# Two-layer graph attention kernel: the sum of the scaled rows and the turned residual moves from VectorE to TensorE

### What is the reference?

```python
def gat_conv(x, src, dst, edge_attr, W, att_src, att_dst, W_edge, att_edge, bias):
    ...
    s = jax.ops.segment_sum(alpha, dst, n)
    alpha = alpha / (s[dst] + 1e-16)
    out = jax.ops.segment_sum(alpha[:, :, None] * h[src], dst, n)
    return out.reshape(n, H) + bias
...
h = jnp.clip(jax.nn.relu(layer_norm(h, pn_w, pn_b)), -10.0, 10.0)
...
g = gat_conv(h, src, dst, tw, g1_w, ...) + h
g = jax.nn.elu(layer_norm(jnp.clip(g, -10.0, 10.0), n1_w, n1_b))
g2 = gat_conv(g, src, dst, tw, g2_w, ...) + g
return jax.nn.elu(layer_norm(jnp.clip(g2, -10.0, 10.0), n2_w, n2_b))
...
x = x + _L1_gnn_ref(h, edge_weight, ...)
```

### What does the change do?

TensorE's `residual` gets a second batch of matmuls: with the identity as the first operand it adds the scaled rows of `nodes[1]` to the turned residual in PSUM. The first matmul of the bank alone carries the start flag. VectorE's second add goes away and its clip reads PSUM. The semaphore `summed` is counted twice in each group, once behind the first sum and once behind the scaling. The root steps, the last steps of the group three before, and `bend` of the group two before now all stand ahead of the wait for TensorE; for the groups past the end, `bend` stays where it was.

```diff
--- before.py
+++ after.py
@@ -1101,9 +1101,12 @@
                 mm.then_inc(S("y"), 1)
 
             def residual(l, g):
-                pe.wait_ge(S("summed"), l * NG + g + 1)
+                pe.wait_ge(S("summed"), 2 * (l * NG + g) + 1)
                 for j in range(min(4, NB - 4 * g)):
-                    mm = pe.matmul(bank(g)[:, j * P:(j + 1) * P], nodes[0][:, 4 * g + j, :], ident[:, :], start=True, stop=True)
+                    pe.matmul(bank(g)[:, j * P:(j + 1) * P], nodes[0][:, 4 * g + j, :], ident[:, :], start=(j == 0), stop=True, skip_group_check=True)
+                pe.wait_ge(S("summed"), 2 * (l * NG + g) + 2)
+                for j in range(min(4, NB - 4 * g)):
+                    mm = pe.matmul(bank(g)[:, j * P:(j + 1) * P], ident[:, :], nodes[1][:, 4 * g + j, :], start=False, stop=True, skip_group_check=True)
                 mm.then_inc(S("resid"), 1)
 
             def normed_T(k, g):
@@ -1393,23 +1396,20 @@
                             run(last, 1)
                             run(root, 1)
                             c.wait(m1)
-                            v.wait_ge(S("summed"), l * NG + i + 1)
-                            m2 = did(v.tensor_tensor(r, r, bc(inv[:, blocks, :], 3, [P, n, H, C]), ALU.mult))
-                            run(root, 1)
+                            v.wait_ge(S("summed"), 2 * (l * NG + i) + 1)
+                            v.tensor_tensor(r, r, bc(inv[:, blocks, :], 3, [P, n, H, C]), ALU.mult).then_inc(S("summed"), 1)
+                            run(root, 2)
                             run(last, 2)
-                            run(root, 1)
+                            run(root)
+                            run(last)
+                            if i >= 2:
+                                bend(k, i - 2)
                             v.wait_ge(S("resid"), l * NG + i + 1)
-                            c.wait(m2)
-                            m2 = did(v.tensor_tensor(m, m, got, ALU.add))
-                            run(root, 1)
-                            run(last, 1)
-                            run(root, 1)
-                            c.wait(m2)
-                            m4 = did(v.tensor_scalar(m, m, -10.0, 10.0, ALU.max, ALU.min))
+                            m4 = did(v.tensor_scalar(m, got, -10.0, 10.0, ALU.max, ALU.min))
                             run(root, 1)
                             run(last, 1)
                     run(last)
-                    if 2 <= i < NG + 2:
+                    if 2 <= i < NG + 2 and not (k > 0 and i < NG):
                         bend(k, i - 2)
                     if i < NG:
                         c.wait(m4)
```

### What did one profiled run look like?

How to read it: one execution, slowest core, us unless ns; L and a number is a source line. 1 busy time by engine, 2 the same in 40 slices (tenths; PEclk the granted TensorE clock), 3 DMA queues, 4 the chain that set the end, 5 groups by cost and what they waited for, 6 DMA issues and landing times.

```text
span 2143.4 us, 33705 instructions
## 1 busy us (share of the span) xinstructions
PE 1481.6 (69%) x9666; PEld 1108.6 (52%) x9667; DVE 1392.9 (65%) x3911; ACT 686.4 (32%) x1017; POOL 1410.1 (66%) x1497
## 2 busy tenths in 40 slices
PE   5978878878886895656740787865656605888654
PEld 2644433434332894555630777754555504777653
DVE  5835434334344988569987677746689877777557
ACT  2323333333333862357731100000477602000004
POOL 1357777777774700477777777777577777777772
PEclk9999989999998996666555999986556557999975
DMA  4986555555557762045552422221355524222211
GB/s 119 366 294 201 171 163 152 167 160 159 167 150 207 261 216 73 8 144 143 142 127 64 145 53 52 54 53 26 94 145 140 146 74 149 77 53 54 54 41 31
DMA packets 155816, 273.10 MB, mean 127 GB/s; under 512 B 31497, under 2 KB 99874, under 8 KB 147135
## 3 DMA queue, kind: packets, MB, share of 16 engines
q1 hardware_dynamic: 100658, 153.38, 22.5%
q0 software_dynamic: 53344, 114.46, 20.1%
q10 hardware_dynamic: 1722, 4.07, 0.8%
HBM read 194.33 MB, written 77.45 MB: 127 GB/s over the span
## 4 chain that ended last, share of the span: by engine, by line
POOL 50%; PE 18%; issue 18%; DMA 7%; DVE 5%; ACT 2%; SPq 1%; POOLq 0%; DVEq 0%; ACTq 0%
POOL ring L629 37%; POOL ring L566 10%; PE ps L1059 5%; DMA ring<-kv_table,idx 2%; DMA v_spill<-ring 2%; PE ps L933 2%; PE ps L1002 1%; PE ps L973 1%; PE ps L962 1%; POOL al L636 1%; PE ps L894 1%; POOL ncol L606 1%; PE ps L1122 1%; PE ps L936 1%; DMA ring<-rate_d 1%
## 5 line engine op out<-in xcount | busy, mean ns | idle before, releaser
L629 POOL DMA_INDIRECT ring<-row_table,srcT x832 | 803.5, 966 | 253.6 <-issue 253.6
L1044 PE MATMUL ps<-ring,wk 128*128 128x128 f32 x3328 | 451.4, 292 | 162.9 <-DVE wk L1921 152.1
L1044 PEld LDWEIGHTS ps<-ring,wk 128*128 128x128 f32 x3328 | 413.0, 200 | 201.1 <-issue 200.3
L566 POOL DMA_INDIRECT ring<-kv_table,idx x416 | 394.4, 948 | 128.8 <-issue 122.4
L1921 DVE TENSOR_SCALAR wk<-iota,relbT 128x256 f32<-128x256 f32 x832 | 276.7, 379 | 154.2 <-PE ps L1044 152.5
L1162 PE MATMUL ps<-A,oh 128*128 128x100 bf16 x2496 | 209.3, 271 | 121.3 <-ACT oh L817 101.5
L1162 PEld LDWEIGHTS ps<-A,oh 128*128 128x128 bf16 x2496 | 189.0, 135 | 141.4 <-issue 108.4
L1681 DVE COPY ring<-ps 8x512 f32<-8x512 f32 x103 | 69.9, 679 | 243.7 <-PE ps L962 243.7
L1847 DVE TENSOR_REDUCE weights<-wk 128x800 f32 (+1 forms) x104 | 163.9, 1576 | 0.1
L1002 PEld LDWEIGHTS ps<-ring 128*128 128x128 f32 x832 | 109.6, 205 | 100.7 <-issue 100.7
L842 ACT ACTIVATE ps<-weights 128x512 f32<-128x512 f32 (+1 forms) x8 | 4.1, 515 | 478.7 <-DVE ring L1910 478.7
(11 more groups left out here) (315 smaller groups left out, 2091.2 us busy)
## 6 DMA issues: line engine op xcount, KB each, us to landing
v_spill<-ring SPq DMA_DIRECT2D x26, 1024.0 KB, 5.7
ring<-v_spill SPq DMA_DIRECT2D x26, 1024.0 KB
src<-lo_d SPq DMA_DIRECT2D x104, 256.0 KB
kv_table<-ring SPq DMA_DIRECT2D x16, 1024.0 KB, 4.5
ring<-row_table,srcT POOLq DMA_INDIRECT x832, 2.5
kv_table<-node SPq DMA_DIRECT2D x8, 1024.0 KB, 5.7
ring<-kv_table,idx POOLq DMA_INDIRECT x440, 5.5
starts_d<-node SPq DMA_DIRECT2D x2, 1664.0 KB
```

The lines of the kernel that those rows point to most:

```text
L566: pool.indirect_dma_start(kv_buf[h][:, j, :], None, kv_table, bass.IndirectOffsetOnAxis(ap=idx[:, h * SUP + j:h * SUP + j + 1], axis=0)).t ...
L629: pool.indirect_dma_start(rows[:, s, j, :], None, row_table[l], bass.IndirectOffsetOnAxis(ap=srcT[:, (half * RS + s) * SUP + j:(half * RS ...
L1044: mm = pe.matmul(acc[:, ds(block * P + half * P, P)], onehot[:, half * P:(half + 1) * P], row, start=False, stop=True, skip_group_check=True)
```

### How long did it take before?

| | before |
|---|---|
| time, median of three runs | 2147.76 us (2144.64 to 2148.29) |
| time of the profiled execution | 2145.13 us |
| its span | 2143.4 us |
| busy: TensorE, VectorE, ScalarE, GpSimd | 1481.6, 1392.9, 686.4, 1410.1 us |
| mean granted TensorE clock | 0.809 |
| `finish(1)`, first add of the residual | starts at 1481.6 us |
| `finish(2)`, last add of the residual | starts at 2129.2 us |

### What happened to the run time?

The kernel needs nearly the same time, 0.22% less.

| | before | after |
|---|---|---|
| median of 18 runs each | 2143.76 us | 2139.89 us |
| ratio, 95% interval | | 0.9978 (0.9971 to 0.9986) |
| profiled execution, its time | 2145.13 us | 2143.97 us |
| its span, mean granted clock | 2143.4 us, 0.809 | 2142.2 us, 0.817 |

The changed kernel is 0.22% faster by the ratio, which is 4.7 us of 2143.76; the two medians alone differ by 3.9 us. Its profiled execution is the slowest of its 18 runs (2135.57 to 2143.97), so the two whole spans differ by less. I therefore measure the two stretches that the change touches, inside the traces. A stretch is cut in two: "groups" runs from the start of the first group's first sum (the add of the bank to the own rows) to the start of the last group's first operation (`inv`), "tail" from there to the end of the last bend.

The account below looks back on a forecast made before the run. VectorE was taken to set the pace, with TensorE at 1.2 GHz sometimes holding it up; +3.5 us (second stretch) and +2.3 (first), less 5 given back, came near +1 us: 2148.0 us, between 2142.0 and 2153.5.

Parts of the forecast that it names:

- VectorE sets the pace and TensorE sometimes holds it up: In the seven groups behind each attention layer, VectorE bounds the time and TensorE, at 1.2 GHz, sometimes delays it.
- A middle group of the first stretch gets 0.2 us longer: First stretch: the new 2 us batch fills TensorE's 2.06 us wait for the bend; about +0.2 us for four groups.
- The sum: Both stretches: +5.8 us of group costs less 5 us given back, near +1 us, with TensorE at 1.2 GHz.
- the other branch: At 2.4 GHz both batches cost half; middle groups gain 0.3 to 0.5 us each, about −7 us with the tails.
- Faster needs the higher clock: Whole kernel: a faster result needs TensorE's higher clock and ends at 2141 us; chance of faster 0.22.
- A middle group of the second stretch gets 0.5 us longer: Second stretch: clip starts 1.2 us later, costs 0.2 more, less hidden bend and root steps; about +0.5 us for four groups.
- The first two groups of a stretch, 0 and 1, pay 0.6 and 0.9 us: Groups 0 and 1 have less to hide the second batch behind: +0.6 and +0.9 us.
- The tails give 1.8 us each back: Tail of each stretch: ScalarE's column is ready before the bend instead of behind the statistics, 1.8 us back in each.
- 1.4 of lead taken off: Last full groups: the earlier column for ScalarE gives back some 0.7 us more, counted within the −5 us.

### Why was the prediction wrong: the new order was worth more than the second batch cost?

**What the measured gain is made of.** The changed kernel was 4.7 us faster (ratio 0.9978), and the main cause is the new order of VectorE's program, not the addition in PSUM. With the order alone, VectorE still adding, the kernel was 4.1 us faster than before (0.9981) and the two stretches 5.87 us shorter. With the move alone, in the old order, it was 9.9 us slower (1.0046). The order does two things. The bend (VectorE's joining of the two halves of ELU) comes earlier, so TensorE can start the next layer's multiplications earlier, and the groups of the first stretch lost 2.16 us with the order alone. The root steps, and with them the column that ScalarE needs to normalise, come earlier, and the second tail (from the start of the last of the seven groups to the last bend) lost 2.02 us; the first tail lost 1.79, about half of it by TensorE's clock, as told below. VectorE's waiting for the turned residual fell from 10.7 us over 14 groups to 1.0 us, but this waiting is not the gain: in the second stretch 4.0 us of it went and the groups took 42.27 us against 42.17, because the root steps now stand in a row, 0.20 us from start to start. In the changed kernel 8.4 us of waiting in 10 groups are left, for a second batch that the new order only covers in part. No run separates what the higher granted clock gave the changed kernel; the estimates below come to 2.2 us in its groups and 0.9 us in its first tail.

**Where the number lies.** The time, 2139.89 us, is below the stated range of 2142.0 to 2153.5. Of the 8.1 us between it and the forecast of 2148.0, 4.0 are the start: the forecast began from the median of three runs, 2147.76, and the median of 18 is 2143.76. Its sum also gives +0.8 us, so 2148.6 and not 2148.0. What is left is the change itself: about neutral was forecast and 4.7 us faster was measured.

**VectorE sets the pace and TensorE sometimes holds it up.** Right. With the order alone VectorE was busy 7.5 of 8 us, and with the order alone and a second batch of matmuls on TensorE whose result nobody reads, the granted clock rose from 0.50 to 1.00 between 1502 and 1510 and left the four middle groups of the first stretch at 29.88 us, against 29.81.

**A middle group of the first stretch gets 0.2 us longer, because the 2.06 us in which TensorE waited for the bend are filled by the new batch.** This step failed. Groups 2 to 5, counted from 0, took 7.58, 8.35, 8.25 and 7.55 us before and 7.75, 7.04, 7.53 and 7.44 us after: 1.97 us shorter together, where 0.8 longer was forecast. With the order alone, without the batch, they were 1.92 us shorter. Two things were missed:

- Behind the bend TensorE has 3.4 us of multiplications for the next layer and 1.1 us of turns, and these kept the next group's turn back: it began 1.6 us after the start of the first sum (1508.86 to 1510.46), though that sum takes 0.63. With the order alone the same work began 2.60 us ahead of the next group (1510.69 to 1513.29) instead of 1.72 (1506.14 to 1507.86), and the group fell from 8.3 to 7.5 us at the same clock.
- The sum was made at 1.2 GHz. From 1494 to 1502 TensorE was busy 6.53 of 8 us, from 1502 to 1510 the granted clock was 0.99, and the two batches took 1.16 and 1.06 us. The prediction had this case, but as the other branch and not as the likeliest. It expected 0.3 to 0.5 us for a middle group from it; the group at 0.99 took 7.04 us where it had taken 8.35, order and clock together.

**Faster needs the higher clock.** This failed too. With the order alone the kernel was 4.1 us faster, with a granted clock of 0.50 to 0.55 in the groups of the first stretch from 1486 to 1518 and of 0.50 in those of the second from 2090 on.

**A middle group of the second stretch gets 0.5 us longer.** Also too much. Groups 2 to 5 together were 0.13 us shorter. Where the clock was low, the two batches took 3.82 us from the start of the turn to the clip (2121.79 to 2125.61), not 4.15. The turn alone had taken 2.12 us to VectorE's next instruction (2106.05 to 2108.17), so the second batch added 1.70 us to the chain, not 2.08. The clip from PSUM took 0.69 us and not the estimated 0.6. There the group took 7.75 us against 7.54, so +0.2. Where the clock rose it took 7.26.

**The first two groups of a stretch, 0 and 1, pay 0.6 and 0.9 us, as they have less to hide the batch behind.** Right in kind, too large: +0.16 and +0.37 us in the first stretch, +0.43 and +0.45 in the second.

**The tails give 1.8 us each back, because the column for ScalarE comes before the bend.** The numbers held, 2.24 and 2.02 us, but the reason is shown for the second tail alone. That one was 11.5 us in every kernel that had the root steps ahead of the wait (11.49 in the changed one, with the order alone, and with the order alone and the unread batch; 11.50 in the changed one with the bend put back behind the clip), and 13.5 us or more in every one that had not (13.51 before, 13.52 with the move alone, 14.24 with only the bend ahead). The first tail does not follow the root steps: it was 18.15 us before, 17.15 with the move alone, 17.83 with only the bend ahead, and 17.80 with the root steps ahead and the bend put back behind the clip. It holds the next layer's multiplications, and it follows the clock too: with the same order it was 16.36 us where 0.88 was granted from 1518 to 1526 and 17.28 where 0.50 was. The changed kernel was granted 0.87 there, and its tail took 15.91. So about 0.9 of the 2.24 us, an estimate from these two kernels, is the clock, and that the forecast for this tail came out is in part luck.

**The sum.** The groups were forecast at +4.4 us (5.8, with 1.4 of lead taken off) and came to −1.44 + 0.75 = −0.69 us. The tails were forecast at −3.6 and came to −4.26. Nearly all of the miss is in the groups. The change was called about neutral and was 0.22% faster.

**What the added batch is worth.** By itself, with the new order around it, nothing that can be measured: 0.9978 with it and 0.9981 without, with intervals of ±0.0008 and ±0.0009. The traces show a balance. In the first stretch two groups at the low clock took 7.75 us with it, against 7.40 and 7.27 without; the group at 0.99 took 7.04 against 7.49. So here the clock counts, as the batch lies in VectorE's wait. In each stretch two of the five full groups behind the first took 7.75 us, with the second batch at 1.91 or 1.92 us; had all five done so, the groups would be 1.24 and 0.97 us longer, an estimate. How often the clock rises like this over the 18 runs is not shown, as one of them has a trace. For VectorE the add of 0.69 us goes, but the clip grows from 0.42 to 0.69 us. Both halves of the order are needed: with the bend ahead alone, VectorE adding, the kernel gained nothing (1.0004), and with the bend put back the changed kernel lost 3.6 us. The root steps ahead were not run by themselves in the kernel that adds on VectorE.

### What carries over to other kernels?

A change that moves an operation and reorders the code around it is two changes; price them apart, and run the order alone first. Moving work into an engine's wait need not be worth the wait: here 9.7 us of waiting went and the groups became 2.06 us shorter. Small steps that need each other's results took longer in a row (0.20 us from start to start) than between long instructions (0.08 us). What paid was what the new order made ready earlier for the other engines, and most of all in the tail, 2.02 us in the second one, where nothing else hides it. Work added to another engine inside the same dependence (sum, turn, add, clip) is paid wherever the waiting engine has nothing else to do: 9.9 us slower for two stretches of seven groups.

### What did the runs show that was not expected?

- A batch of four matmuls in each of five groups, read by nobody, raised the granted clock from 0.50 to 1.00 between 1502 and 1510, at the same VectorE time (7.50 and 7.52 of 8 us). It ended before the last groups, the clock there was 0.50 where it had been 0.88 without the batch, and the first tail was 0.92 us longer.
- The bend ahead of the wait, without the root steps ahead of it, only moved VectorE's waiting: 7.6 us less for the turned residual, 8.5 us more for ScalarE.
- The second batch, queued right behind the first on TensorE, added 1.70 us to the chain at the low clock, where the first took 2.08 us.
- Between the two stretches, where nothing was changed, one execution of each kernel took 543.0 us before and 546.2 after, and between 543.0 and 547.1 over the seven kernels traced. That spread is not explained. The timed differences agree with the stretches to 0.3 us for the changed kernel, the move alone and the unread batch (−4.7 against −4.95, +9.9 against +9.80, −5.4 against −5.65), and to 1.3 to 1.9 us for the other three (−4.1 against −5.87, −1.1 against +0.81, +0.9 against −0.42).
